# Edge stages of a graph network kernel: attribute and weight loads and message stores begun from ACT's queue

## The chip, the cores and the metric

The kernel runs on one core of a Trainium2 chip. The metric is the device time of one launch, in microseconds (us). Six names are used below: PE is TensorE, DVE is VectorE, ACT is ScalarE, POOL is GpSimd, SP is SyncE (it issues transfers and computes nothing), and ACTq or SPq is the sequencer of ACT or SP where it issues a DMA.

## What is computed

Four layers of a graph network over 50,000 nodes with 64 features and 50,000 edges sorted by destination. Each layer is fed with h = relu(layernorm(x)) and its result is added to x. The change touches the edge work of the first two layers:

```python
edge_index = jnp.stack([src, dst])
h = jnp.maximum(_layernorm(x), 0.0)
# layer 0, gated edges
z = jnp.concatenate([h[dst], h[src], edge_attr_64], axis=-1)
m = jax.nn.sigmoid(z @ W_f + b_f) * jax.nn.softplus(z @ W_s + b_s)
m = m * jnp.exp(-edge_weight ** 2 / SIGMA ** 2 / 2.0)[:, None]
x = x + jax.ops.segment_sum(m, dst, num_segments=50000) + h

h = jnp.maximum(_layernorm(x), 0.0)
# layer 1, plain edges
e = jnp.concatenate([h[src], h[dst], edge_weight1], axis=1)
m = jax.nn.relu(e @ W1 + b1) @ W2 + b2
x = x + jax.ops.segment_sum(m, dst, num_segments=50000)
```

Layer 2 (two rounds of attention with five heads) and layer 3 (a normalised sum with batch norm) follow; the change leaves them alone.

## The kernel before

**Stages.** build() runs one stage after the other: setup, node_pass, gated_edges (layer 0), extra_pass, node_pass, plain_edges (layer 1), extra_pass, and then the stages of layers 2 and 3. Each stage is a program per engine, and a barrier stands between stages.

**Blocks.** Both edge stages go over 98 blocks (NB) of 4 tiles (BLK) of 128 edges. blocks() writes out the first 6 blocks (LEAD) and then loops with 4 blocks in each turn (UN). Buffers that transfers fill or empty are rings of 4 (RINGS): z (gathered rows), near, relb, att or aux, and m (messages). Those between engines are mostly pairs.

**What one block needs.** POOL gathers source rows (NearRows.gather, line 817). SP loads, in NearRows.load (lines 821 to 831): the destinations within a window (relb, line 824), four near tiles of node rows (line 828) after it has read four tile numbers into registers (line 825), and prepared rest rows (line 830). Each load waits for z_used of the block four before.

**gated_edges** (lines 875 to 1069), block n:
- SP: near.load(n), then the attribute tile att (line 920), then the message store of block n - 5 (LATE, line 931). The last block has a load of its own (lines 922 to 927).
- DVE, body n: hotT(n) from relb (line 840), the window sums of block n - 4 into acc (line 732), then message(n - 2): softplus (line 1045) and the product into m (line 1052). The product waits for m_out, that the buffer's message of four blocks before is stored.
- PE, body n: turn(n) (transposes and near rows into zTp, lines 851 and 855, and att into aTp, line 960), scatter(n - 2) (line 716), project(n) (lines 971 to 978). turn(n) waits for hotT(n); scatter waits for the message, for ACT's hot and for DVE's additions of the block before it.
- ACT, body n: copies(n) of zTp and aTp (lines 1001 and 1003), gates(n - 1) (lines 1009 to 1019), hot(n - 1) (lines 703 and 707).

**plain_edges** (lines 1072 to 1272), block n:
- SP: near.load(n), the edge weights aux (line 1122), the store of block n - 5 (line 1133).
- DVE, body n: hotT(n), register reads of the windows, digits(n) (lines 1247 and 1248), the additions of block n - 3 (lines 732 and 735), message(n - 1) (line 1254). message waits for mp and for m_out of the ring buffer.
- PE, body n: turn(n), second(n - 1) (line 1163), degrees(n - 1) (line 1170), scatter(n - 2), first_layer(n) (lines 1183 and 1185), which raises u_ready.
- ACT, body n: copy of zTp (line 1213), hot(n - 1), wait for u_ready n + 1, uT(n) (line 1218), for which second(n) waits.

Each engine works its queue in order. need(eng, sem, count) is a wait that is left out when the count is zero or less.

Of the kernel before, what the change touches and what calls it, by code (L numbers as in the profile page):

```python
# [104 lines left out]
def need(eng, sem, count):  # L105

    if not (isinstance(count, int) and count <= 0):
        eng.wait_ge(sem, count)
# [561 lines left out]
                    sp.wait_ge(n_out[k], outs * (groups // 2))  # L670


def blocks(eng, body, lead=LEAD, unroll=UN):

    for n in range(lead):
        body(n, n, 0)
    with eng.Fori(0, (NB - lead) // unroll) as i:
        for u in range(lead, lead + unroll):
            body(i * unroll + u, u, i)


def has(n, least):

    return not (isinstance(n, int) and n < least)
# [190 lines left out]
def gated_edges(nc, io, S):  # L875
# [5 lines left out]
    with Phase(nc) as ctx:  # L881
# [26 lines left out]
        with nc.Block() as block:  # L908
# [4 lines left out]

            @block.sync
            def _(sp):
                def load(n, u):
                    k = u % RINGS
                    near.load(sp, n, u)
                    need(sp, att_used, n - RINGS + 1)
                    sp.dma_start(att[k][:, :, :], io["edge_attr_64"][ds(n * BLK * P, BLK * P), :].rearrange("(b p) c -> p b c", p=P)).then_inc(att_in[k], 32)  # L920

                def load_last(n, u):
                    k, full, r0 = u % RINGS, LAST_E // P, n * BLK * P
                    near.load(sp, n, u)
                    sp.wait_ge(att_used, n - RINGS + 1)
                    sp.dma_start(att[k][:, 0:full, :], io["edge_attr_64"][r0:r0 + full * P, :].rearrange("(b p) c -> p b c", p=P)).then_inc(att_in[k], 16)
                    sp.dma_start(att[k][0:LAST_E - full * P, full, :], io["edge_attr_64"][r0 + full * P:E, :]).then_inc(att_in[k], 16)

                def store(n, u):
                    sp.wait_ge(m_ready, n + 1)  # L930
                    sp.dma_start(m_rows[ds(n, 1)].rearrange("g p b c -> (g p) b c")[:, :, 0:C], m[u % RINGS][:, :, 0:C]).then_inc(m_out[u % RINGS], 16)

                near.store_rest(sp)
                sp.wait_ge(s_blank, 1)
                for n in range(LEAD):
                    load(n, n)
                    if n >= LATE:
                        store(n - LATE, n - LATE)
                with sp.Fori(0, (NB - LEAD) // UN - 1) as i:
                    for u in range(LEAD, LEAD + UN):  # L940
                        load(i * UN + u, u)
                        store(i * UN + u - LATE, u - LATE)
                for n in range(NB - UN, NB):
                    (load if n < NB - 1 else load_last)(n, n)
                    store(n - LATE, n - LATE)
                for n in range(NB - LATE, NB):
                    store(n, n)
                for k in range(RINGS):
                    sp.wait_ge(m_out[k], 16 * len(range(k, NB, RINGS)))

            @block.tensor
            def _(pe):
# [41 lines left out]

            @block.scalar
            def _(act):
                def copies(n, u):
                    k = u % 2
                    act.wait_ge(z_used, n + 1)
                    need(act, pre_ready, n - 1)  # L1000
                    nc.scalar.copy(zT[k][:, :], zTp[:, :]).then_inc(zT_ready, 1)
                    act.wait_ge(att_used, n + 1)
                    nc.scalar.copy(aT[k][:, :], aTp[:, :]).then_inc(aT_ready, 1)

                def gates(n, u):
                    k = u % 2
                    act.wait_ge(pre_ready, n + 1)
                    need(act, m_ready, n - 1)
                    nc.scalar.activation(by_half(ab[k]), pre[k][:, :, 0:2, C:2 * C], ACT.Abs).then_inc(s_step, 1)
                    nc.scalar.activation(by_half(ef[k]), pre[k][:, :, 0:2, 0:C], ACT.Exp, scale=-1.0).then_inc(f_step, 1)  # L1010
                    act.wait_ge(s_step, 2 * n + 1)
                    nc.scalar.activation(ab[k][:, :, :], ab[k][:, :, :], ACT.Exp, scale=-1.0).then_inc(s_step, 1)
                    act.wait_ge(f_step, 2 * n + 1)
                    nc.scalar.activation(ef[k][:, :, :], ef[k][:, :, :], ACT.Ln, bias=1.0).then_inc(f_step, 1)
                    act.wait_ge(s_step, 2 * n + 2)
                    nc.scalar.activation(ln[k][:, :, :], ab[k][:, :, :], ACT.Ln, bias=1.0).then_inc(sg_ready, 1)
                    act.wait_ge(f_step, 2 * n + 2)
                    for t in range(BLK):
                        nc.scalar.activation(sg[k][:, t, :], ef[k][:, t, :], ACT.Exp, scale=-1.0,
                                             bias=S["gate"][:, ds(n * BLK + t, 1)]).then_inc(sg_ready, 1)  # L1020

                def body(n, u, i):
                    copies(n, u)
                    if has(n, 1):
                        gates(n - 1, u + 1)
                        sums.hot(act, n - 1, (u + 1) % 2)
                nc.scalar.preload_act_table_set("natural_log_exp_and_others")
                blocks(act, body)
                gates(NB - 1, NB - 1)
                sums.hot(act, NB - 1, 1)  # L1030

            @block.vector
            def _(dve):
# [38 lines left out]
def plain_edges(nc, io, S):  # L1072
# [6 lines left out]
    with Phase(nc) as ctx:  # L1079
# [27 lines left out]
        with nc.Block() as block:  # L1107
# [4 lines left out]

            @block.sync
            def _(sp):
                ew = io["edge_weight1"].rearrange("n a -> a n")
                ew_rows = ew[0, 0:(NB - 1) * BLK * P].rearrange("(n r h e) -> n r h e", r=2, h=2, e=P)

                def load(n, u):
                    k = u % RINGS
                    near.load(sp, n, u)  # L1120
                    need(sp, u_ready, n - RINGS + 1)
                    sp.dma_start(aux[k][:, :, :], ew_rows[ds(n, 1)].rearrange("n r h e -> (n h) r e")).then_inc(aux_in[k], 32)

                def load_last(n, u):
                    k, r0 = u % RINGS, n * BLK * P
                    near.load(sp, n, u)
                    sp.wait_ge(u_ready, n - RINGS + 1)
                    sp.dma_start(aux[k][:, 0, :], io["edge_weight1"][r0:r0 + 2 * P, :].rearrange("(h e) a -> h (e a)", h=2)).then_inc(aux_in[k], 16)
                    sp.dma_start(aux[k][0:1, 1, 0:LAST_E - 2 * P], ew[:, r0 + 2 * P:E]).then_inc(aux_in[k], 16)

                def store(n, u):
                    sp.wait_ge(m_ready, n + 1)
                    sp.dma_start(m_rows[ds(n, 1)].rearrange("g p b c -> (g p) b c")[:, :, 0:WIDTH], m[u % RINGS][:, :, 0:WIDTH]).then_inc(m_out[u % RINGS], 16)

                near.store_rest(sp)
                sp.wait_ge(s_blank, 1)
                for n in range(LEAD):
                    load(n, n)
                    if n >= LATE:
                        store(n - LATE, n - LATE)  # L1140
                with sp.Fori(0, (NB - LEAD) // UN - 1) as i:
                    for u in range(LEAD, LEAD + UN):
                        load(i * UN + u, u)
                        store(i * UN + u - LATE, u - LATE)
                for n in range(NB - UN, NB):
                    (load if n < NB - 1 else load_last)(n, n)
                    store(n - LATE, n - LATE)
                for n in range(NB - LATE, NB):
                    store(n, n)
                for k in range(RINGS):  # L1150
                    sp.wait_ge(m_out[k], 16 * len(range(k, NB, RINGS)))

            @block.tensor
            def _(pe):
# [51 lines left out]

            @block.scalar
            def _(act):
                def body(n, u, i):
                    k = u % 2  # L1210
                    act.wait_ge(z_used, n + 1)
                    need(act, u_ready, n - 1)
                    nc.scalar.copy(zT[k][:, :], zTp[k][:, :]).then_inc(zT_ready, 1)
                    if has(n, 1):
                        sums.hot(act, n - 1, 1 - k)
                    act.wait_ge(u_ready, n + 1)
                    need(act, mp_ready, n - 1)
                    nc.scalar.activation(uT[k][:, :], uTp[k][:, :], ACT.Relu, bias=S["b1"][:, 0:1]).then_inc(uT_ready, 1)
                blocks(act, body)
                sums.hot(act, NB - 1, 1)  # L1220

            @block.vector
            def _(dve):
# [1072 lines left out]
```

## Time and profile before

| | us |
|---|---|
| median of 3 runs | 6377.15 (6376.19 to 6378.73) |
| the profiled execution, its time | 6375.71 |
| its span, first to last instruction | 6373.9 |
| PE busy | 4337.3 (68%) |
| DVE busy | 3542.3 (56%) |
| ACT busy | 3032.0 (48%) |
| POOL busy | 3108.8 (49%) |
| mean granted clock of PE | 0.852 |

Busy time counts computing instructions; register work, branches and waits are left out, so a queue can be full while its engine counts as idle. SP has no busy time of its own. A line of the timeline gives the start, the length, the engine, the source line, the operation with output and inputs, the count, and in brackets how long the engine had been idle before and what ended that. Where several instructions of a kind follow each other, one line stands for them. The granted clock is a share of TensorE's full 2.4 GHz.

### The profile page before, as it was taken

The page shows a single profiled execution, that of the slowest core. Times are in us where ns is not written, and L with a number is a line of the kernel's source. Part 1 is how long each engine was busy: PE and PEld are TensorE (multiplying, and loading weights), DVE is VectorE, ACT ScalarE, POOL GpSimd, SP SyncE. Part 2 cuts the span into 40 slices and gives each one's busy share as a digit, 9 for nine tenths or more (in the row PEclk, how much of TensorE's full clock was granted, in tenths as well). Part 3 has the DMA queues.
Part 4 walks back from the last instruction along what each step waited for, and adds up shares of the span by engine and source line. Part 5 has one row for each costly group of instructions (what it writes and reads, how often), then busy time and mean ns, then how long its engine had stood idle before and what let it go on. Part 6 is the DMA issues. An engine that isn't in the chain of part 4 may idle for free. (4 is left out here: it accounts for less than half of the span.)

```text
span 6373.9 us, 130410 instructions
## 1 busy us (share of the span) xinstructions
PE 4337.3 (68%) x30675; PEld 3010.0 (47%) x30675; DVE 3542.3 (56%) x7574; ACT 3032.0 (48%) x6332; POOL 3108.8 (49%) x3351
## 2 busy tenths in 40 slices
PE   0079992599942999944885569999168777035564
PEld 0067771377731666623663236666046544035552
DVE  3934447677774222238778932222576688952246
ACT  0379994365643444423771224444057522345547
POOL 0066650566613555513676865554057599047730
PEclk6589995799966999976998989999589899567775
DMA  7556664566657444421324544444123233532223
GB/s 192 153 126 147 146 147 122 122 130 129 129 140 185 109 109 109 109 74 29 70 68 99 128 101 109 109 109 105 49 50 70 65 79 69 126 69 52 53 61 127
DMA packets 1476554, 664.92 MB, mean 104 GB/s; under 512 B 935137, under 2 KB 1427597, under 8 KB 1474674
## 3 DMA queue, kind: packets, MB, share of 16 engines
q1 hardware_dynamic: 1392864, 587.39, 37.1%
q0 software_dynamic: 64256, 65.93, 6.0%
q10 hardware_dynamic: 19320, 10.38, 0.6%
q8 instruction: 34, 0.56, 0.0%
q14 instruction: 80, 0.66, 0.0%
HBM read 393.69 MB, written 269.08 MB: 104 GB/s over the span
## 5 line engine op out<-in xcount | busy, mean ns | idle before, releaser
L817 POOL DMA_INDIRECT z_e<-h_d,src_i x784 | 766.7, 978 | 439.0 <-PE zTp_e L855 248.9
L1529 ACT ACTIVATE leak_l<-tp_l,bcat 128x512 f32<-128x512 f32 x588 | 404.4, 688 | 805.5 <-PE tp_l L1497 801.1
L732 DVE TENSOR_TENSOR acc<-acc,part_e 128x128 f32 x1176 | 337.2, 287 | 557.8 <-PE part_e L716 341.5
L703 ACT ACTIVATE hot_e<-iota_n,rel 128x256 f32<-128x256 f32 x1176 | 500.9, 501 | 237.6 <-PE part_e L716 228.6
L1555 DVE COPY zT_l<-zTp_l 128x512 f32<-128x512 f32 x196 | 135.6, 692 | 846.3 <-PE zTp_l L855 846.3
L716 PE MATMUL part_e<-z_e,hot_e 128*128 128x128 f32 x1568 | 282.2, 354 | 430.1 <-DVE acc L1322 232.0
L817 POOL DMA_INDIRECT z_l<-g_d,src_i x392 | 386.2, 985 | 341.6 <-PE zTp_l L855 247.6
L817 POOL DMA_INDIRECT z_l<-h_d,src_i x392 | 386.4, 986 | 340.8 <-PE zTp_l L855 246.8
L1295 POOL DMA_INDIRECT z_e<-h_d,src_i x392 | 370.8, 946 | 337.6 <-POOLq L85 205.5
L851 PE MATMUL zTp_e<-ident,z_e 128*128 128x128 f32 x784 | 173.2, 303 | 485.2 <-DMA z_e<-rest_d 485.2
L703 ACT ACTIVATE hot_m<-iota_n,rel 128x256 f32<-128x256 f32 x784 | 334.1, 496 | 351.5 <-PE part_m L716 218.7
L716 PEld LDWEIGHTS part_e<-z_e,hot_e 128*128 128x128 f32 x1568 | 260.3, 260 | 452.1 <-DVE acc L1322 232.3
L716 PE MATMUL part_m<-m_m,hot_m 128*128 128x128 f32 x3136 | 413.8, 285 | 82.7 <-DVE acc L732 82.7
L716 PEld LDWEIGHTS part_m<-m_m,hot_m 128*128 128x128 f32 x3136 | 376.6, 191 | 181.0 <-DVE acc L732 170.0
L716 PE MATMUL part_e<-m_e,hot_e 128*128 128x128 f32 x3136 | 391.6, 278 | 16.2 <-DVE acc L732 8.5
L716 PEld LDWEIGHTS part_e<-m_e,hot_e 128*128 128x128 f32 x3136 | 375.0, 193 | 35.0 <-DVE acc L732 19.7
L1486 PE MATMUL alp_l<-leak_l,acat 128*32 128x512 f32 x1960 | 375.8, 600 | 3.3 <-ACT leak_l L1534 3.3
L1497 PE MATMUL tp_l<-zT_l,wcat 128*128 128x256 f32 x1176 | 372.5, 398 | 1.6 <-DVE zT_l L1555 1.6
L732 DVE TENSOR_TENSOR acc<-acc,part_m 128x138 f32 x784 | 234.6, 299 | 211.3 <-issue 101.7
L1497 PE MATMUL tp_l<-zT_l,wswap_l 128*128 128x256 f32 x1176 | 351.3, 380 | 0.0
L851 PEld LDWEIGHTS zTp_e<-ident,z_e 128*128 128x128 f32 x784 | 79.1, 141 | 569.5 <-issue 557.9
L1534 ACT ACTIVATE leak_l<-tp_l,bcat 128x256 f32<-128x256 f32 x784 | 307.7, 475 | 72.5 <-PE tp_l L1503 72.5
(346 smaller groups left out, 11089.2 us busy)
## 6 DMA issues: line engine op xcount, KB each, us to landing
near_e<-near_d SPq DMA_DIRECT2D x784, 64.0 KB
near_l<-near_d SPq DMA_DIRECT2D x784, 64.0 KB, 1.9
h_d<-h SPq DMA_DIRECT2D x84, 448.0 KB, 4.1
near_d<-h SPq DMA_DIRECT2D x84, 448.0 KB, 4.5
m_d<-m_m SPq DMA_DIRECT2D x196, 138.0 KB
relb_e<-rel_d SPq DMA_DIRECT2D x196, 128.0 KB
z_e<-rest_d SPq DMA_DIRECT2D x196, 128.0 KB
relb_l<-rel_d SPq DMA_DIRECT2D x196, 128.0 KB, 3.3
```

The costliest lines, as they stand in the source:

```text
L703: ins = self.nc.scalar.activation(self.hots[k][:, t, :], self.S["iota_n"][:, :], ACT.Abs, scale=-1.0, bias=self.S["rel"][:, ds(n * BLK + t ...
L716: mm = self.nc.tensor.matmul(self.parts[t // 2][:, t % 2, w, :], self.hots[k][:, t, w * P:(w + 1) * P], m[:, t, :], start=True, stop=True)
L732: ins = self.nc.vector.tensor_tensor(x, x, part[:, t % 2, :, 0:x.shape[2]], ALU.add)
L817: self.nc.gpsimd.indirect_dma_start(out=self.z[n % RINGS][:, t, SIDES[t % 2]], out_offset=None, in_=self.table[:, :], in_offset=bass.Indir ...
L851: self.nc.tensor.matmul(zTp[:, t * P:(t + 1) * P], self.z[k][:, t, :], ident[:, :], start=(t == 0), stop=False, is_transpose=True, skip_gr ...
L1295: nc.gpsimd.indirect_dma_start(out=z[k][:, t, 0:C], out_offset=None, in_=S["h_d"][:, :], in_offset=bass.IndirectOffsetOnAxis(ap=S["src_i"] ...
L1486: mm = nc.tensor.matmul(alp[at:at + STRIP, :], acat[:, q, :], leak[k][:, q, :], start=(q in (0, 1, 2)), stop=(q not in (0, 2)))
L1497: mm = nc.tensor.matmul(by_side(tp[q])[:, side], left[:, q, :], by_side(zT[k])[:, side], start=True, stop=True)
L1529: nc.scalar.activation(leak[u % 2][:, q, :], tp[q][:, :], ACT.Relu, bias=bcat[:, 0, q:q + 1], scale=1.0 - SLOPE).then_inc(leak_ready, 1)
L1534: nc.scalar.activation(by_side(leak[u % 2][:, 3 + q, :])[:, side], tp[3 + side][:, q * 2 * P:(q + 1) * 2 * P].rearrange("p (r e) -> p r e" ...
L1555: nc.vector.tensor_copy(zT[k][:, :], zTp[k][:, :]).then_inc(zT_ready, 1)
```

## The change

In both edge stages SP's program is cut to near.store_rest and near.load of every block. The load of att or aux and the store of m move to ACT's program. ACT waits for s_blank, issues the loads of blocks 0 to 3, and then in body n issues the load of block n + 4 and the store of block n - 5. In gated_edges both stand between copies(n) and gates(n - 1); in plain_edges they stand at the end of the body, after uT. The last five stores and the final waits for m_out stand at the end of ACT's program. blocks() gets a tail of blocks that are written out, so that the last load can be its own.

```diff
-def blocks(eng, body, lead=LEAD, unroll=UN):
+def blocks(eng, body, lead=LEAD, unroll=UN, tail=0):
...
-    with eng.Fori(0, (NB - lead) // unroll) as i:
+    with eng.Fori(0, (NB - lead - tail) // unroll) as i:
...
+    for n in range(NB - tail, NB):
+        body(n, n, 0, True)
...
@@ gated_edges, sync
                 near.store_rest(sp)
-                sp.wait_ge(s_blank, 1)
                 for n in range(LEAD):
-                    load(n, n)
-                    if n >= LATE:
-                        store(n - LATE, n - LATE)
-                with sp.Fori(0, (NB - LEAD) // UN - 1) as i:
+                    near.load(sp, n, n)
+                with sp.Fori(0, (NB - LEAD) // UN) as i:
                     for u in range(LEAD, LEAD + UN):
-                        load(i * UN + u, u)
-                        store(i * UN + u - LATE, u - LATE)
...
+                        near.load(sp, i * UN + u, u)
@@ gated_edges, scalar
+                def load(n, u):
+                    k = u % RINGS
+                    need(act, att_used, n - RINGS + 1)
+                    act.dma_start(att[k][:, :, :], io["edge_attr_64"][ds(n * BLK * P, BLK * P), :].rearrange("(b p) c -> p b c", p=P)).then_inc(att_in[k], 32)
...
+                def store(n, u):
+                    act.wait_ge(m_ready, n + 1)
+                    act.dma_start(m_rows[ds(n, 1)].rearrange("g p b c -> (g p) b c")[:, :, 0:C], m[u % RINGS][:, :, 0:C]).then_inc(m_out[u % RINGS], 16)
...
-                def body(n, u, i):
+                def ahead(n, u):
+                    (load_last if isinstance(n, int) and n == NB - 1 else load)(n, u)
+
+                def body(n, u, i, last=False):
                     copies(n, u)
+                    if not (last and n + RINGS >= NB):
+                        ahead(n + RINGS, u + RINGS)
+                    if has(n, LATE):
+                        store(n - LATE, u + UN - LATE)
                     if has(n, 1):
                         gates(n - 1, u + 1)
                         sums.hot(act, n - 1, (u + 1) % 2)
                 nc.scalar.preload_act_table_set("natural_log_exp_and_others")
-                blocks(act, body)
+                act.wait_ge(s_blank, 1)
+                for n in range(RINGS):
+                    load(n, n)
+                blocks(act, body, tail=2 * UN)
                 gates(NB - 1, NB - 1)
                 sums.hot(act, NB - 1, 1)
+                for n in range(NB - LATE, NB):
+                    store(n, n)
+                for k in range(RINGS):
+                    act.wait_ge(m_out[k], 16 * len(range(k, NB, RINGS)))
@@ plain_edges, scalar
                     act.wait_ge(u_ready, n + 1)
                     need(act, mp_ready, n - 1)
                     nc.scalar.activation(uT[k][:, :], uTp[k][:, :], ACT.Relu, bias=S["b1"][:, 0:1]).then_inc(uT_ready, 1)
-                blocks(act, body)
+                    if not (last and n + RINGS >= NB):
+                        ahead(n + RINGS, u + RINGS)
+                    if has(n, LATE):
+                        store(n - LATE, u + UN - LATE)
+                act.wait_ge(s_blank, 1)
+                for n in range(RINGS):
+                    load(n, n)
+                blocks(act, body, tail=2 * UN)
```

The sync part of plain_edges changes as that of gated_edges does. Its load on ACT waits for u_ready n - 3 and fills aux, and its store takes 65 columns of m.

## Rows read from the trace of the kernel before

**Rows 1.** Busy time by stage: us, busy (instructions) of each engine, PEclk, DMA share, GB/s.

```profile
345.00:982.00 637.00, 618.79 (x5488) 482.75 (x5488) 286.35 (x878) 580.24 (x1568) 380.40 (x387) 0.99 0.62 141
...
1188.00:1812.00 624.00, 615.58 (x4896) 443.11 (x4897) 473.83 (x1854) 364.52 (x686) 377.24 (x388) 0.98 0.61 124
```

**Rows 2.** Waits from 400 to 900 us: engine, line, awaited: total us, times, longest.

```profile
PEld part_e L716 <- DVE acc L732: 17.2, 39, 0.6
```

**Rows 3.** SP's queue in time, gated_edges: start us, us, engine, line, operation.

```profile
604.27 0.35 SPq L824 DMA_DIRECT2D relb_e<-rel_d  x1
...
609.08 0.44 SPq L920 DMA_DIRECT2D att_e<-in_edge_attr_dram  x1
...
609.79 0.41 SPq L931 DMA_DIRECT2D m_d<-m_e  x1
...
610.48 0.35 SPq L824 DMA_DIRECT2D relb_e<-rel_d  x1
```

**Rows 4.** One tile's instructions up to 610.4 us: count: ns min/median/max, first and last start.

```profile
L824 SPq DMA_DIRECT2D relb_e<-rel_d x43: 345/346/459, 341.6 to 604.3; - x43
...
L1001 ACT COPY zT_e<-zTp_e x41: 566/586/587, 351.3 to 606.2; 128x512 f32<-128x512 f32 x41
```

**Rows 5.** ACT, DVE and PE in time, gated_edges; in brackets idle before.

```profile
600.24 0.38 ACT L1003 COPY aT_e<-aTp_e 128x256 f32<-128x256 f32 x1
...
600.51 0.40 ACT L1009 ACTIVATE ab_e<-pre_e 128x256 f32<-128x256 f32 x1
...
603.22 0.43 DVE L1052 TENSOR_TENSOR m_e<-ln_e,sg_e 128x256 f32<-128x256 f32 x1 [0.61 <-ACT sg_e L1019]
...
613.00 0.63 PEld L716 LDWEIGHTS part_e<-m_e,hot_e 128*128 128x128 f32 x5 [0.60 <-DVE acc L732]
```

**Rows 6.** DMA issues on ACT's queue: one in attention_logits, and a kind in set-up.

```profile
2603.92 0.26 ACTq L1522 DMA_DIRECT2D al_d<-logit_l  x1
...
L370 ACTq DMA_DIRECT2D att_row<-in_L_gnn_att_dram x6: 447/528/720, 37.0 to 71.0; - x6
```

**Rows 7.** All engines in time, plain_edges.

```profile
1501.40 0.92 DVE L840 TENSOR_SCALAR hotT_e<-relb_e,iota_p 128x512 f32<-128x512 bf16 x2 [0.16 <-issue]
...
1503.82 0.44 PE L851 MATMUL zTp_e<-ident,z_e 128*128 128x128 f32 x2
...
1503.93 0.48 ACT L1218 ACTIVATE uT_e<-uTp_e,b 128x256 f32<-128x256 f32 x1 [1.02 <-PE uTp_e L1185]
...
1505.36 0.30 SPq L1122 DMA_DIRECT2D aux_e<-in_edge_weight_dram  x1
...
1505.84 0.42 SPq L1133 DMA_DIRECT2D m_d<-m_e  x1
...
1506.06 0.15 DVE L735 TENSOR_TENSOR deg_in<-deg_in,part_e 128x2 f32 x1
...
1506.77 1.92 PEld L716 LDWEIGHTS part_e<-m_e,hot_e 128*128 128x128 f32 x16
...
1507.19 0.42 DVE L1254 TENSOR_TENSOR m_e<-mp_e,b1b 128x256 f32<-128x256 f32 x1
...
1507.53 0.89 DVE L840 TENSOR_SCALAR hotT_e<-relb_e,iota_p 128x512 f32<-128x512 bf16 x2
```

**Rows 8.** One tile's instructions in plain_edges, up to 1501 and 1504.5 us.

```profile
L1254 DVE TENSOR_TENSOR m_e<-mp_e,b1b x49: 416/419/426, 1203.9 to 1500.8; 128x256 f32<-128x256 f32 x49
...
L1133 SPq DMA_DIRECT2D m_d<-m_e x47: 415/417/418, 1216.4 to 1499.8; - x47
...
L1218 ACT ACTIVATE uT_e<-uTp_e,b x50: 474/476/478, 1199.4 to 1503.9; 128x256 f32<-128x256 f32 x50
```

**Rows 9.** DMA issues: line, count, KB each, median us from issue to landing.

```profile
g_d<-gout_a SPq DMA_DIRECT2D x98, 128.0 KB, 2.0
```

**Rows 10.** The last edge stage, copied_edges: a window, and one scatter on PE.

```profile
5700.00:6100.00 400.00, 234.47 (x1280) 216.25 (x1280) 92.16 (x320) 219.94 (x399) 302.64 (x320) 0.77 0.26 53
...
5910.35 3.07 PE L716 MATMUL part_e<-z_e,hot_e 128*128 128x128 f32 x16 [2.93 <-ACT hot_e L707]
```

More of the change, by code:

```diff
@@ L915, in _ @@
             def _(sp):
[L916 to L931, printed above, removed]
                 near.store_rest(sp)
-                sp.wait_ge(s_blank, 1)
                 for n in range(LEAD):
-                    load(n, n)
-                    if n >= LATE:
-                        store(n - LATE, n - LATE)
-                with sp.Fori(0, (NB - LEAD) // UN - 1) as i:
+                    near.load(sp, n, n)
+                with sp.Fori(0, (NB - LEAD) // UN) as i:
                     for u in range(LEAD, LEAD + UN):
-                        load(i * UN + u, u)
-                        store(i * UN + u - LATE, u - LATE)
[L943 to L949, printed above, removed]
+                        near.load(sp, i * UN + u, u)
             @block.tensor
@@ L996, in _, with load_last @@
             def _(act):
+                def load(n, u):
+                    k = u % RINGS
+                    need(act, att_used, n - RINGS + 1)
+                    act.dma_start(att[k][:, :, :], io["edge_attr_64"][ds(n * BLK * P, BLK * P), :].rearrange("(b p) c -> p b c", p=P)).then_inc(att_in[k], 32)
+                def load_last(n, u):
+                    k, full, r0 = u % RINGS, LAST_E // P, n * BLK * P
+                    act.wait_ge(att_used, n - RINGS + 1)
+                    act.dma_start(att[k][:, 0:full, :], io["edge_attr_64"][r0:r0 + full * P, :].rearrange("(b p) c -> p b c", p=P)).then_inc(att_in[k], 16)
+                    act.dma_start(att[k][0:LAST_E - full * P, full, :], io["edge_attr_64"][r0 + full * P:E, :]).then_inc(att_in[k], 16)
+                def store(n, u):
+                    act.wait_ge(m_ready, n + 1)
+                    act.dma_start(m_rows[ds(n, 1)].rearrange("g p b c -> (g p) b c")[:, :, 0:C], m[u % RINGS][:, :, 0:C]).then_inc(m_out[u % RINGS], 16)
                 def copies(n, u):
@@ L1114, in _ @@
             def _(sp):
[L1115 to L1133, printed above, removed]
                 near.store_rest(sp)
-                sp.wait_ge(s_blank, 1)
                 for n in range(LEAD):
[L1138 to L1141, printed above, removed]
+                    near.load(sp, n, n)
+                with sp.Fori(0, (NB - LEAD) // UN) as i:
                     for u in range(LEAD, LEAD + UN):
[L1143 to L1151, printed above, removed]
+                        near.load(sp, i * UN + u, u)
             @block.tensor
@@ L1208, in _, with load, load_last, store @@
             def _(act):
-                def body(n, u, i):
+                ew = io["edge_weight1"].rearrange("n a -> a n")
+                ew_rows = ew[0, 0:(NB - 1) * BLK * P].rearrange("(n r h e) -> n r h e", r=2, h=2, e=P)
+                def load(n, u):
+                    k = u % RINGS
+                    need(act, u_ready, n - RINGS + 1)
+                    act.dma_start(aux[k][:, :, :], ew_rows[ds(n, 1)].rearrange("n r h e -> (n h) r e")).then_inc(aux_in[k], 32)
+                def load_last(n, u):
+                    k, r0 = u % RINGS, n * BLK * P
+                    act.wait_ge(u_ready, n - RINGS + 1)
+                    act.dma_start(aux[k][:, 0, :], io["edge_weight1"][r0:r0 + 2 * P, :].rearrange("(h e) a -> h (e a)", h=2)).then_inc(aux_in[k], 16)
+                    act.dma_start(aux[k][0:1, 1, 0:LAST_E - 2 * P], ew[:, r0 + 2 * P:E]).then_inc(aux_in[k], 16)
+                def store(n, u):
+                    act.wait_ge(m_ready, n + 1)
+                    act.dma_start(m_rows[ds(n, 1)].rearrange("g p b c -> (g p) b c")[:, :, 0:WIDTH], m[u % RINGS][:, :, 0:WIDTH]).then_inc(m_out[u % RINGS], 16)
+                def ahead(n, u):
+                    (load_last if isinstance(n, int) and n == NB - 1 else load)(n, u)
+                def body(n, u, i, last=False):
                     k = u % 2
@@ L1218, in body @@
                     nc.scalar.activation(uT[k][:, :], uTp[k][:, :], ACT.Relu, bias=S["b1"][:, 0:1]).then_inc(uT_ready, 1)
-                blocks(act, body)
+                    if not (last and n + RINGS >= NB):
[6 more added lines that the diff above has]
+                blocks(act, body, tail=2 * UN)
                 sums.hot(act, NB - 1, 1)
+                for n in range(NB - LATE, NB):
+                    store(n, n)
+                for k in range(RINGS):
+                    act.wait_ge(m_out[k], 16 * len(range(k, NB, RINGS)))
             @block.vector
```

## The prediction, written before the changed kernel ran

> **What bounds the kernel now.** The change touches two stages, gated_edges (about 345 to 982 us) and plain_edges (about 1188 to 1812 us), each 98 blocks of 512 edges. I read busy time by stage first [rows 1]: TensorE is busy 618.79 of 637 us and 615.58 of 624 us at a granted clock of 0.99 and 0.98, so both stages run at PE's pace, 637 / 98 = 6.5 us a block in one and 624 / 98 = 6.4 in the other with their ramps. Inside them the period is (606.2 - 351.3) / 40 = 6.37 us [rows 4] and (1503.9 - 1199.4) / 49 = 6.21 us [rows 8].
>
> Then the waits of the gated stage from 400 to 900 us [rows 2]. PE waits for VectorE's additions (17.2 us in 39 waits, every second block) and for no DMA. ACT has next to no slack here: 580.24 us busy of 637 [rows 1].
>
> Then the queue of SP [rows 3]. It is solid: row-index load at 604.27, the next at 610.48, one block in 6.21 us, issues and register work without a gap. That looks like a bound. The counts say otherwise [rows 4]: when SP issued the 43rd row-index load (604.3 us), PE was in its 41st turn, whose copy on ACT starts at 606.2. What SP issues is used two blocks, some 12 us, later. SP is busy, not late.
>
> **Part 1, gated_edges: two issues move into ACT's path.** Per block SP loses the attribute load and the message store, and ACT does them in body between copies(n) and gates(n-1), 98 times each. No new wait holds: the load waits for att_used n+1, which copies(n) has just waited for, and store(n-5) waits for a message that gates(n-1) needs anyway. But the issues take the sequencer. On SP they take 0.44 and 0.41 us, and from the start of the one to the first issue of the next block (609.08 to 610.48) it is 1.40 us, register instructions included [rows 3]. ACT's own issues stand between 0.26 us (four rows) and 0.72 (the longest of a 128-row kind in set-up) [rows 6], so two cost 0.7 to 1.7 us with register work; I take 1.3, from SP's row for the same transfers. Of this a bit is hidden: the copy aT starts at 600.24 and the first gate activation at 600.51 [rows 5], and the sequencer can issue while the copy runs (0.27 us until the next may start). So everything that ACT makes after its copies comes about 1.1 us later.
>
> Who waits for it: DVE's message(n-1) waits for the last gate, then DVE makes hotT, then adds window sums, and PE's scatter(n-1) waits for the first two additions: at 613.00 PE had already stood 0.60 us for them [rows 5]. Scatter, project and the next turn follow on PE, and then ACT copies again. This loop (ACT, DVE, PE, ACT) takes two blocks, 2 x 6.37 = 12.7 us, and in half of its blocks has no slack. It gets 1.1 us longer, so a block gets 0.55 us longer: 97 x 0.55 = **+53 us** (bounds: 0.4 us of delay that slack hides in part, +15; 1.7 us, +85). If the work that ACT does were simply the sum (580.24 / 98 = 5.9 us busy, plus 1.3), the period would be 7.2 us and the cost 81, inside the same bounds. The m_out wait of DVE stays covered: the store begins about 0.7 us after the load, lands 2.0 us later [rows 9], and message(n-1) comes 2.71 us after the first gate activation (600.51 to 603.22 in the trace), by my delays over 1 us after the landing.
>
> **Part 2, plain_edges: a wait that was long past becomes a loop.** ACT has slack here: before uT it idles 1.02 us for PE, and after uT at 1503.93 nothing of ACT is due until PE's next turn is done, 2 us later [rows 7]. Issuing the weight load and the store (0.30 and 0.42 us) by itself costs nothing. What counts is when the store comes. The new order on ACT in body n is: copy, hot, wait for u_ready n+1 (the end of PE's first_layer(n)), uT, load(n+4), store(n-5). DVE's message(n-1), in DVE body n, writes the ring buffer of block n-5 and waits for just that store. Before, SP was far ahead: at the 49th message (1500.8 us) 47 stores were out and the 45th was needed [rows 8]. Now the needed one is issued after first_layer(n), while DVE would have run message(n-1) right after PE's second(n-1), some 3 us before that. And behind message(n-1) on DVE's queue stands hot(n+1), for which PE's turn(n+1) waits, and turn(n+1) is the very next thing on PE after first_layer(n). No deadlock, but a loop over one block:
> - first_layer(n) done, uT starts (1503.93 in the trace). The store's issue starts 0.7 us later: 0.2 us of register work, then 0.48 us from weight load to store (1505.36 to 1505.84) [rows 7].
> - It lands 2.0 us after its issue (128 KB to memory, 98 of them) [rows 9]; bounds 1.5 and 3.3 us.
> - message to the end of hotT: 1507.19 to 1507.53 + 0.89 = 1.23 us, 1.5 at a loop's edge [rows 7]; with 0.2 us for two semaphores, 1.5.
> - So the turn starts 4.2 us after uT starts, where it now starts at 1503.82, 0.1 us before it.
> - From the turn to the next uT PE works without a gap: one period, 6.2, plus the 0.1. To this come DVE's additions, now late: from hotT's start to the second addition's end 1501.40 to 1506.21 = 4.8 us; PE reaches its scatter 2.95 us after the turn starts (1503.82 to 1506.77), that is 3.95 after hotT started. PE waits 0.9 us [rows 7].
> - Period at the full clock: 4.2 + 6.3 + 0.9 = 11.4 us instead of 6.21, **+5.2**.
> - TensorE's clock. With 4.2 us of idle PE in every block it won't stay at 2.4 GHz. In the last edge stage PE is busy 234.47 of 400 us and is granted 0.77; after 2.93 us idle 16 scatter matmuls took 3.07 us there [rows 10], against 1.92 for the loads of the same 16 here [rows 7]. I expect such a stretch at 1.2 GHz at the start of each block, 1 to 1.7 us lost in turn, second and degrees, of which the 0.9 us in which PE waits for DVE anyway hides a part: +0.7 (bounds 0 and +2.5).
>
> So 12.1 us a block. It starts with message 4, 93 blocks with a turn behind them: 93 x 5.9 = **+549 us**. Bounds: landing 1.5 and no clock loss gives 10.9 us, +436; landing 3.3, or 2.5 of clock loss, gives about 13.8, +705.
>
> **What is removed.** SP gets 1.3 us a block back and waits for z_used instead: worth nothing, since its loads had 12 us to spare. Ramps: the first blocks of each stage get their loads 1.3 us a block sooner, within 2 us in all. Tails: the last five stores are issued after the last hot; they take 5 x 0.5 us and 2.0 to land, 4.5 us, beside the last scatter (about 2 us on PE) and its additions on DVE: 0 to 3 us a stage.
>
> **A rule weighed.** SP's row is one solid run of issues in 6.21 us. The Trainium skill, "Perfetto Trace Analysis", section "DMA Optimizations", advises balancing DMAs over the engines that can issue them when the issuing engine looks busy, and loads on one engine with stores on another. By it this change would help; that is the third rival. Against it speaks "DMA: Bandwidth & Descriptors", section "Issuing engines are not separate DMA queues": starting DMAs from several engines saves only sequencer time. The counts side with the second.
>
> **The sum.** Profiled execution 6375.7 us (span 6373.9) + 53 + 549 = 6978; the median of the runs is 1.4 us higher, so **6980 us**.
>
> **Rivals.**
> 1. Only ACT's path counts (the loop in plain_edges is not there, because the store needed is an older one than I read, or lands in time): +53 and the ramps, 6430 us. For it: ACT has 2 us of slack there. Against: the count in finish/message, 16 x r with r the block's turn of the ring, asks for block n-5. 7%.
> 2. The loop, and PE at 1.2 GHz for the whole stage: the block's 6.2 us of PE become about 10 (3.07 / 1.92 = 1.6 times), in which DVE's late additions are hidden, and the waits stay 4.2, with some 0.6 for the transitions: 14.8 us; 93 x 8.6 = 800, 7230 us with the gated stage's share. For it: 4.2 us of idle PE is longer than the 2.93 of rows 10. Against: 0.77 in the last edge stage with PE busy only 59%. 7%.
> 3. The other side: SP's solid queue is what holds PE. Then its relief removes at most what PE idles in the two stages, 637 - 618.79 = 18.2 and 624 - 615.58 = 8.4 us [rows 1]: 6377 - 27 = 6350 us. It decides if near rows arrive just as the turn wants them. Against: two blocks' distance, and no PE wait on a DMA [rows 2, 4]. 3%.
> 4. The transfers move without any effect (store lands before the message, ACT's issues run beside its activations): within 0.2%, 6377 us. 2%.
>
> **Chances and range.** My forecast 81%, rivals 7, 7, 3, 2. 0.2% (13 us) is about what a measurement of this kernel can tell from no change. Faster 3%, same 2%, slower 95%. The forecast's own bounds are 6375.7 + 15 + 436 = 6827 and 6375.7 + 85 + 705 = 7166; the ends are unlikely together, and rivals 1 and 2 lie outside and stay out: 6820 to 7150.
>
> **What would show it.** plain_edges: DVE's m_e waits for a DMA m_d<-m_e or stands idle some 4 us each block; PE's zTp_e L851 waits for DVE hotT_e; period near 12 us, PE busy near 60%, granted clock below 0.9; the stage 1170 us long. gated_edges: 0.8 to 1.1 us idle on ACT between aT_e and ab_e with two ACTq issues in it, DVE's wait for ACT grown, PE's wait for DVE additions grown from 0.2 to 0.8 us a block, stage about 690 us, clock still 1. The other stages unchanged. It would be wrong if in plain_edges the store landed before DVE wants its buffer, or if an issue on ACT took much less or more than on SP.

## The result and the profile after

The changed kernel takes 7126.27 us (median, 7118.13 to 7132.22) against 6376.64 us (6372.15 to 6380.33) for the kernel before beside it: 1.1175 times, with an interval of 1.1163 to 1.1187, or +750 us. The profiled execution spans 7118.1 us where it spanned 6373.9, +744.

Where the microseconds lie, by the copies of zTp on ACT, 98 in each of the two stages: count, ns min/median/max, first and last start. Before:

```profile
L1001 ACT COPY zT_e<-zTp_e x98: 566/587/587, 351.3 to 968.9; 128x512 f32<-128x512 f32 x98
L1213 ACT COPY zT_e<-zTp_e x98: 586/587/588, 1196.4 to 1797.6; 128x512 f32<-128x512 f32 x98
```

After:

```profile
L990 ACT COPY zT_e<-zTp_e x98: 566/586/587, 355.6 to 1035.3; 128x512 f32<-128x512 f32 x98
L1206 ACT COPY zT_e<-zTp_e x98: 586/586/587, 1268.9 to 2539.2; 128x512 f32<-128x512 f32 x98
```

Gated_edges: 617.6 to 679.7 us, +62. Plain_edges: 601.2 to 1270.3, +669. The other 13 us lie ahead of the first copy (4), between the two stages' copies (6) and behind the last (3).

Busy time by stage, the columns of [rows 1], for gated_edges, plain_edges and the middle of plain_edges:

```profile
350.00:1052.00 702.00, 630.27 (x5479) 490.96 (x5480) 280.80 (x877) 586.10 (x1568) 367.03 (x386) 0.97 0.52 127
1232.00:2562.00 1330.00, 871.24 (x4901) 601.57 (x4901) 474.20 (x1891) 364.20 (x686) 382.27 (x411) 0.75 0.25 59
1400.00:2400.00 1000.00, 666.32 (x3695) 460.55 (x3696) 353.25 (x1406) 274.58 (x517) 279.43 (x296) 0.75 0.24 58
```

PE is idle a third of plain_edges, and its busy time there is 871 us for the matmuls that took 616 [rows 1]; the granted clock is 0.75. So there are two things to explain: idle time and clock.

Waits in plain_edges from 1400 to 2400 us (awaited: total us, times, longest):

```profile
ACT zT_e L1206 <- PE zTp_e L857: 555.2, 74, 8.3
DVE m_e L1258 <- DMA m_d<-m_e: 552.2, 74, 8.1
PEld zTp_e L853 <- DVE hotT_e L842: 369.9, 74, 5.7
PE zTp_e L853 <- DVE hotT_e L842: 336.4, 74, 5.3
```

Each of the four stands once in every block, and a block takes 1000 / 74 = 13.5 us. DVE's wait for the store and PE's wait for DVE are new. ACT's wait for PE was there before, but it was 1.5 us a block (1250 to 1750 us) and is 7.5 now:

```profile
ACT zT_e L1213 <- PE zTp_e L855: 117.7, 81, 1.5
```

DVE waits for the store, PE for DVE, ACT for PE, and ACT is also what issues the store: a loop. One turn of it in time, all engines (the kinds of line of [rows 7]):

```profile
1902.41 0.47 ACT L1211 ACTIVATE uT_e<-uTp_e,b 128x256 f32<-128x256 f32 x1 [2.53 <-PE uTp_e L1157]
1902.56 0.25 ACTq L1187 DMA_DIRECT2D aux_e<-in_edge_weight_dram  x1
1902.98 0.42 ACTq L1197 DMA_DIRECT2D m_d<-m_e  x1
1905.57 0.42 DVE L1258 TENSOR_TENSOR m_e<-mp_e,b1b 128x256 f32<-128x256 f32 x1 [7.77 <-DMA m_d<-m_e]
1906.19 0.88 DVE L842 TENSOR_SCALAR hotT_e<-relb_e,iota_p 128x512 f32<-128x512 bf16 x2 [0.19 <-issue]
...
1907.12 0.69 PE L853 MATMUL zTp_e<-ident,z_e 128*128 128x128 f32 x2 [4.76 <-DVE hotT_e L842]
...
1907.74 1.12 PE L857 MATMUL zTp_e<-hotT_e,near_e 128*64 128x128 f32 x8
...
1911.48 1.51 PE L1142 MATMUL count_e<-hot_hi_e,hot_lo_e 128*128 128x392 bf16 x4
...
1912.79 2.19 PE L718 MATMUL part_e<-m_e,hot_e 128*128 128x128 f32 x16
...
1916.24 0.47 ACT L1211 ACTIVATE uT_e<-uTp_e,b 128x256 f32<-128x256 f32 x1 [2.30 <-PE uTp_e L1157]
```

From uT to the store's issue it is 0.57 us, from there to the message 2.59, and to the turn 1.55: 4.71 together. PE then works 9.12 us to the next uT; this block is a little longer than the mean. The same block in two stretches, from the turn up to the scatter and from the scatter on:

```profile
1907.00:1912.70 5.70, 5.58 (x28) 3.67 (x29) 3.60 (x17) 2.04 (x5) 1.33 (x2) 0.50 0.10 17
1912.70:1916.00 3.30, 3.30 (x23) 2.58 (x22) 0.00 (x0) 1.20 (x2) 2.44 (x3) 0.91 0.53 126
```

Turn, second and degrees run at a granted clock of 0.50, which is 1.2 GHz, behind 4.76 us in which PE stood still; scatter and first_layer run near the full clock.

Gated_edges, waits from 450 to 950 us:

```profile
DVE m_e L1055 <- DMA m_d<-m_e: 63.0, 72, 1.1
PEld part_e L718 <- DVE acc L734: 54.9, 36, 2.0
...
ACT ab_e L998 <- issue: 32.7, 54, 0.8
```

PE's wait for the additions was 17.2 us in 39 waits [rows 2] and is 54.9 in 36. ACT's idle time ahead of its first gate is there, as forecast. The first line was not forecast: DVE's product waits for the store here too, in nearly every block. Before, in the same window, the product waited in the same place for the last gate:

```profile
DVE m_e L1052 <- ACT sg_e L1019: 48.8, 79, 0.6
```

So 48.8 / 79 = 0.62 us a block has become 63.0 / 72 = 0.88, and only the difference is new. Two blocks in time:

```profile
650.58 0.34 SPq L826 DMA_DIRECT2D relb_e<-rel_d  x1
...
650.94 0.41 ACTq L974 DMA_DIRECT2D att_e<-in_edge_attr_dram  x1
650.98 0.38 ACT L992 COPY aT_e<-aTp_e 128x256 f32<-128x256 f32 x1
651.59 0.40 ACTq L984 DMA_DIRECT2D m_d<-m_e  x1
...
652.18 0.39 ACT L998 ACTIVATE ab_e<-pre_e 128x256 f32<-128x256 f32 x1 [0.83 <-issue]
...
654.88 0.66 PE L857 MATMUL zTp_e<-hotT_e,near_e 128*64 128x128 f32 x8
655.31 0.42 DVE L1055 TENSOR_TENSOR m_e<-ln_e,sg_e 128x256 f32<-128x256 f32 x1 [1.03 <-DMA m_d<-m_e]
...
657.06 0.41 ACTq L974 DMA_DIRECT2D att_e<-in_edge_attr_dram  x1
657.29 0.57 ACT L990 COPY zT_e<-zTp_e 128x512 f32<-128x512 f32 x1
...
657.71 0.40 ACTq L984 DMA_DIRECT2D m_d<-m_e  x1
657.76 0.38 ACT L992 COPY aT_e<-aTp_e 128x256 f32<-128x256 f32 x1
...
658.22 0.38 ACT L998 ACTIVATE ab_e<-pre_e 128x256 f32<-128x256 f32 x1
...
661.00 0.42 DVE L1055 TENSOR_TENSOR m_e<-ln_e,sg_e 128x256 f32<-128x256 f32 x1 [0.69 <-DMA m_d<-m_e]
```

From aT's start to ab's it was 0.27 us [rows 5]; now it is 1.20 in the first block and 0.46 in the second, where the load's issue (657.06) comes before the copies (657.29) that stand ahead of it in the program.

That the transfers did move to ACT's queue shows in the DMA queues (packets, MB, share), before

```profile
q10 hardware_dynamic: 19320, 10.38, 0.6%
```

and after:

```profile
q10 hardware_dynamic: 174980, 49.29, 3.0%
```

### The profile page after: what moved, and what is told of

The parts are those of the page before. It is cut to its first block and busy times, and to the rows that moved or that the text cites. A ratio compares the mean times of both kernels' runs of the same rounds, so it can differ in the third digit from the quotient of the medians.

```text
span 7118.1 us, 130284 instructions
## 1 busy us (share of the span) xinstructions
PE 4600.5 (65%) x30675; PEld 3173.4 (45%) x30675; DVE 3531.1 (50%) x7574; ACT 3037.4 (43%) x6332; POOL 3086.2 (43%) x3351
## 5 line engine op out<-in xcount | busy, mean ns | idle before, releaser
L819 POOL DMA_INDIRECT z_e<-h_d,src_i x784 | 744.1, 949 | 1167.0 <-PE zTp_e L857 977.1
L853 PE MATMUL zTp_e<-ident,z_e 128*128 128x128 f32 x784 | 219.5, 372 | 907.3 <-DMA z_e<-rest_d 491.1
L853 PEld LDWEIGHTS zTp_e<-ident,z_e 128*128 128x128 f32 x784 | 95.5, 171 | 1012.6 <-issue 543.0
L1299 POOL DMA_INDIRECT z_e<-h_d,src_i x392 | 370.8, 946 | 337.7 <-POOLq L85 205.8
L718 PE MATMUL part_e<-m_e,hot_e 128*128 128x128 f32 x3136 | 423.8, 292 | 71.2 <-DVE acc L734 65.6
L718 PEld LDWEIGHTS part_e<-m_e,hot_e 128*128 128x128 f32 x3136 | 418.5, 209 | 100.5 <-DVE acc L734 70.8
L1258 DVE TENSOR_TENSOR m_e<-mp_e,b1b 128x256 f32<-128x256 f32 x98 | 41.6, 425 | 697.5 <-DMA m_d<-m_e 688.9
L1206 ACT COPY zT_e<-zTp_e 128x512 f32<-128x512 f32 x98 | 57.4, 586 | 751.1 <-PE zTp_e L857 751.1
```

The lines of the kernel that those rows point to most:

```text
L718: mm = self.nc.tensor.matmul(self.parts[t // 2][:, t % 2, w, :], self.hots[k][:, t, w * P:(w + 1) * P], m[:, t, :], start=True, stop=True)
L819: self.nc.gpsimd.indirect_dma_start(out=self.z[n % RINGS][:, t, SIDES[t % 2]], out_offset=None, in_=self.table[:, :], in_offset=bass.Indir ...
L853: self.nc.tensor.matmul(zTp[:, t * P:(t + 1) * P], self.z[k][:, t, :], ident[:, :], start=(t == 0), stop=False, is_transpose=True, skip_gr ...
L1299: nc.gpsimd.indirect_dma_start(out=z[k][:, t, 0:C], out_offset=None, in_=S["h_d"][:, :], in_offset=bass.IndirectOffsetOnAxis(ap=S["src_i"] ...
```

## The experiments

My theory: the loss is the loop uT, store, message, hotT, turn, plus ACT's path in gated_edges. The rivals: ACT's issuing as such, SP's relief, and the share of the clock.

**One stage at a time.** First gated_edges alone is changed (e1), then plain_edges alone (e2). The other stage's function is that of before.

> gated_edges as changed, plain_edges as before. If the two stages add up as the profile after the change says, the gated stage gives its own share back alone: the stage 66 us longer (626 to 692 us), total 6377 + 70 = 6447 us. If part of that stage's loss came from anything that plain_edges left behind, it would be off by more than 10 us.

> plain_edges as changed, gated_edges as before. Theory (store, landing, message, hotT, turn as one loop of one block): 13.57 us a block, the stage 675 us longer, total about 7052 us. Rival (the SP queue of the gated stage or its transfers carry over): less than 7030 or more than 7075 us.

Measured: 6436.73 us, 1.009 (1.0073 to 1.0107), +58; and 7049.92, 1.1053 (1.103 to 1.1075), +672. The first is 10 us under its expectation, just at the limit that was set. The sum is 730, with both stages changed it is 750. In the traces the two stages do add: the zTp copies span 677.9 us in the one and 1269.3 in the other, within 2 us of after. The three intervals (some 11, 14 and 8 us either way) nearly allow 20 us, and no run decides what it is.

**The store one block earlier, plain_edges (e3b).** ACT still issues everything at the same place; the store lags 4 blocks instead of 5.

```diff
 def plain_edges(...)
+    LATE = 4
```

> As plain only, but ACT stores the message of block n - 4 instead of n - 5 at the end of body n. The message of block n - 1 then waits for a store that was issued one body earlier. Theory (only the moment at which the store is issued costs): it lands about 3.2 us after uT(n - 1) starts, where the message comes 3.3 us after it, so the loop is gone and the stage is back at 6.2 to 6.4 us a block: 6375 to 6400 us in all, granted clock near 1. Rival (the issues on ACT, or ACT's queue as such, cost the time): ACT issues the same transfers in the same place, so 7000 us or more. Second rival (landing is 1 us later under load): 6.9 to 7.5 us a block, 6440 to 6500 us.

Measured: 6384.14 us, 1.0009 (1.0 to 1.0019). From 1250 to 1750 us:

```profile
1250.00:1750.00 500.00, 500.00 (x4010) 359.47 (x4008) 389.27 (x1523) 298.39 (x561) 314.99 (x322) 1.00 0.55 127
```

PE has no gap and the full clock; DVE's wait for the store is down to 6.7 us in 18 blocks of 80. The message of block n - 1 now waits for a store that was issued one body earlier, and that takes 666 of the 672 us away. So the moment at which the awaited store is issued was the cause; issuing from ACT as such costs 12 us at most here, by the interval.

**What the clock's share is (e4).** The loop of e2 stays, and PE's idle time is filled: eight matmuls into a bank of uTp that first_layer overwrites, ahead of each turn. This is extra work, and the output doesn't depend on it.

```diff
+                    if has(n, 5):
+                        need(pe, uT_ready, n - 1)
+                        for _ in range(8):
+                            nc.tensor.matmul(uTp[u % 2][:, :], S["w1b"][:, :], S["iota_n"][:, :], start=True, stop=True, skip_group_check=True)
                     near.turn(
```

> As plain only, with 8 more matmuls of 128 x 128 by 256 columns per block on PE ahead of each turn, where PE waits for hotT anyway; their result is overwritten. If the clock takes its share of the 13.57 us a block (turn, second and degrees at 1.2 GHz, about 1.7 us a block beyond what DVE's late additions hide), filling the wait holds 2.4 GHz: 11.9 us a block, some 160 us less than plain only, about 6890 us, granted clock near 1, though PE does more work. If the clock costs nothing (all of it is hidden behind DVE's additions), the time is the same as plain only, or longer by the fill that does not fit the wait.

Measured: 6887.03 us, 1.0797 (1.0776 to 1.0819): more work, and 163 us less than e2's 7049.92. Window, wait and a few lines in time:

```profile
1400.00:2200.00 800.00, 709.42 (x4514) 509.93 (x4512) 325.84 (x1295) 253.24 (x477) 265.42 (x273) 1.00 0.28 68
...
DVE m_e L1261 <- DMA m_d<-m_e: 385.1, 69, 5.9
...
1903.31 0.47 ACT L1214 ACTIVATE uT_e<-uTp_e,b 128x256 f32<-128x256 f32 x1 [2.02 <-PE uTp_e L1160]
...
1903.94 0.42 ACTq L1200 DMA_DIRECT2D m_d<-m_e  x1
1906.37 0.42 DVE L1261 TENSOR_TENSOR m_e<-mp_e,b1b 128x256 f32<-128x256 f32 x1 [5.53 <-DMA m_d<-m_e]
...
1907.64 0.44 PE L853 MATMUL zTp_e<-ident,z_e 128*128 128x128 f32 x2 [0.72 <-DVE hotT_e L842]
```

The clock is 1.00 in this window, the loop is intact, and its period is 800 / 69 = 11.6 us. So the loop at the full clock costs 11.6 - 6.2 = 5.4 us a block, and the clock 163 / 93 = 1.75 more. Together they are 7.15 us, and 93 x 7.15 = 665 of the 672 us.

**The store at another place in ACT's body, plain_edges (e8).** It stands right after the copy of zTp, still 5 blocks late.

```diff
                     nc.scalar.copy(zT[k][:, :], zTp[k][:, :]).then_inc(zT_ready, 1)
+                    if has(n, LATE):
+                        store(n - LATE, u + UN - LATE)
...
-                    if has(n, LATE):
-                        store(n - LATE, u + UN - LATE)
                 act.wait_ge(s_blank, 1)
```

> plain_edges as changed, but ACT issues the store of block n - 5 right after the copy of zTp, ahead of hot, instead of behind uT; the weight load stays behind uT; gated_edges as before. The loop is then: turn(n) done, copy, store issued 0.3 us after it, landed and message 2.6 us later, hotT 1.3 to 1.5, turn(n + 1) at 4.4 us after turn(n) ended, and 1.95 us of turn: 6.4 us a block. It touches PE's own 6.2 us, and DVE's additions come late against PE by what is left of 0.9 us, about 6.7 us a block, clock near 1: 6377 + 93 x 0.5 = 6425 us (6400 to 6450). Rival (ACT's queue costs a fixed price per store, wherever it is issued): about 7050 us as plain only.

Measured: 6507.47 us, 1.0207 (1.0191 to 1.0223). The direction holds, +132 in place of +672. The size was missed, 6400 to 6450 had been expected. One turn of the loop:

```profile
1599.59 0.33 SPq L826 DMA_DIRECT2D relb_e<-rel_d  x1
...
1599.73 0.42 ACTq L1196 DMA_DIRECT2D m_d<-m_e  x1
...
1603.49 0.42 DVE L1257 TENSOR_TENSOR m_e<-mp_e,b1b 128x256 f32<-128x256 f32 x1 [1.17 <-DMA m_d<-m_e]
...
1604.84 0.44 PE L853 MATMUL zTp_e<-ident,z_e 128*128 128x128 f32 x2
...
1607.08 0.43 ACTq L1196 DMA_DIRECT2D m_d<-m_e  x1
```

From issue to message it is 3.76 us, not 2.59. The loop of store, message, turn and zTp's copy is 1607.08 - 1599.73 = 7.35 us there, and its clock is 1.00 (1400 to 1900 us). That SP's load, begun 0.14 us before, lengthens the store is argued, not shown; no run moved that load alone.

**Gated_edges: the path and the wait apart.** All three change gated_edges alone. First both transfers on ACT with the store one block earlier, LATE = 4 (e5); then, with LATE 5, the load on ACT and the store back on SP (e6), and the store on ACT and the load back on SP (e6b).

> As gated only, but ACT stores the message of block n - 4 instead of n - 5, so that DVE's product finds its buffer free one body earlier. Theory one (two causes: ACT's activations start later, and DVE's product waits 0.3 to 0.4 us beyond the last gate for the store to land): the wait of m_e for the DMA goes, 0.35 us in each arc of the loop over two blocks, 0.18 us a block and 17 us in all, and PE's waits get short enough for the clock to stay up; 6405 to 6420 us. Theory two, that of the prediction (only the delay of ACT counts): as gated only, 6437 us.

> Only the attribute load of gated_edges moves to ACT; the store stays on SP, plain_edges as before. ACT's sequencer is held 0.65 us instead of 1.3 between copies and gates, of which 0.2 is hidden; no landing wait. By the loop over two blocks: 0.45 / 2 = 0.2 us a block, 6377 + 22 = 6400 us. If the store and its landing are what costs, 6377 to 6385. If ACT is the bound by the sum of its work, 6377 + 60.

> Only the store of gated_edges moves to ACT; the attribute load stays on SP, plain_edges as before. The same 0.65 us on ACT, and the store is issued 0.6 us earlier than in gated only, so it lands before the last gate: 6400 us as load only. If the landing counts even then, 6415 or more, with a wait of m_e for the DMA in the profile.

Measured: 6417.16 us, 1.0063 (1.0046 to 1.008), with no wait for the store left and a clock of 1.00 from 450 to 950 us; 6385.93, 1.0015 (1.0005 to 1.0024); 6398.36, 1.0033 (1.002 to 1.0046), the wait for the store still there (58.2 us in 75). So of the 58 us ACT's two issues make 41, and the wait for the store about 18. The load alone makes 9.5, where 22 had been expected: its trace has at most 0.2 us of idle time ahead of ab_e, where two issues made up to 0.8. The store alone came out as expected (6400), but with a wait that was not: its store was to land before the last gate. The parts don't add (9.5 + 22 against 58). That two issues in a row outlast the copies and one hardly does fits these idle times; it is argued from them.

**Both issues behind ACT's work for the block (e7).** They stand after hot(n - 1), in gated_edges alone, LATE 5.

```diff
                     copies(n, u)
-                    if not (last and n + RINGS >= NB):
-                        ahead(n + RINGS, u + RINGS)
-                    if has(n, LATE):
-                        store(n - LATE, u + UN - LATE)
                     if has(n, 1):
                         gates(n - 1, u + 1)
                         sums.hot(act, n - 1, (u + 1) % 2)
+                    if not (last and n + RINGS >= NB):
+                        ahead(n + RINGS, u + RINGS)
+                    if has(n, LATE):
+                        store(n - LATE, u + UN - LATE)
```

> As gated only, but ACT issues load and store at the end of its body, behind the long Relu over hot (1.06 us), instead of between copies and gates. The sequencer then issues while ACT computes and while it waits for PE's turn; what is not covered is at most 1.3 - 0.96 - 0.4 us. Theory (the place of the issues in ACT's order costs, not the issues themselves): 6377 to 6390 us, no wait of m_e for the DMA. Rival (ACT has no room for 1.3 us more of sequencer time in a block): 6430 us or more.

Measured: 6674.11 us, 1.0468 (1.0451 to 1.0485), +298, far from the 6377 to 6390 that I expected. I had again counted the store as covered. The product of block n - 1 needs gates(n - 1) and the store of n - 5, and both stand in the same ACT body; now 2.8 us of hot lie between them. The trace:

```profile
700.27 0.40 ACTq L984 DMA_DIRECT2D m_d<-m_e  x1
...
702.96 0.42 DVE L1055 TENSOR_TENSOR m_e<-ln_e,sg_e 128x256 f32<-128x256 f32 x1 [5.47 <-DMA m_d<-m_e]
...
705.79 3.78 PE L718 MATMUL part_e<-m_e,hot_e 128*128 128x128 f32 x16 [4.70 <-DVE acc L734]
```

It is a loop through the store again, closed in every second block. The slow clock comes back too (0.86 from 500 to 1100 us), here in the scatter: 3.78 us for 16 matmuls that took 1.95 at the full clock. The number alone would also fit the rival, that ACT has no room for two issues (6430 us or more). With the same order and LATE = 4 (e7b) the two part:

> As gated at the end of ACT's body, but the store is that of block n - 4 instead of n - 5. The product of DVE belongs to the gates of the same ACT body, so with n - 5 it waited for a store behind it (5.5 us in one block of two); with n - 4 the store it needs was issued one body before. Theory: both causes of the gated stage are gone, the landing wait and the later activations: 6377 to 6392 us, no wait of m_e for the DMA. Rival (1.3 us more of sequencer time per block on ACT costs wherever it stands): 6417 us as with n - 4 between copies and gates, or more.

Measured: 6372.7 us, 0.9996 (0.9987 to 1.0006). The wait for the store is down to 2.6 us in 4 blocks (400 to 900 us). Both costs of gated_edges are gone with both transfers on ACT, and the rival with them.

**A better version?** The additions on DVE are what PE waits for in gated_edges. First the kernel before with its window numbers read into registers a block ahead of the additions (e9), then both stages repaired on ACT, as in e3b and e7b, and with that early read (e12).

```diff
                     if has(n, 4):
-                        sums.add(dve, n - 4, sums.windows(dve, n - 4))
+                        sums.add(dve, n - 4, los if los is not None else sums.windows(dve, n - 4))
+                    if has(n, 3) and u + 1 != LEAD and u + 1 != LEAD + UN:
+                        early[u + 1] = sums.windows(dve, n - 3)
```

> The kernel before, with one edit in gated_edges on DVE: where blocks are written out one behind the other, the window numbers for the next block's additions are read ahead of the wait for the gates, in time in which DVE is idle, instead of behind hotT. DVE idles 0.8 us for these reads on the path product, hotT, additions, scatter. Theory (that path closes the loop over two blocks in half of the blocks): in three of four blocks the additions come 0.8 us sooner and PE's 0.22 us a block of waiting for them mostly goes: 98 x 0.15 to 0.22 = 15 to 21 us less, 6356 to 6362 us. If PE alone were the bound, nothing changes: 6377 us.

> The changed kernel with both stages repaired: in both stages the store lags 4 blocks instead of 5 (LATE 4), in gated_edges both issues stand after hot(n - 1), and DVE reads the window numbers for its additions one block sooner. My theory (the loss is the loop through the store plus ACT's path, and nothing in the fact that ACT issues): the parts add, 6376 + 8 (plain, e3b, 6384 against 6378) - 3 (gated, e7b, 6373 against 6376) - 6 (the early reads, e9) = 6375, between 6365 and 6385, within 0.2% of before; no wait of DVE for an m_d<-m_e transfer in either stage; granted clock 0.99 or more from 450 to 950 and from 1250 to 1750 us. The rival (SP's relief is worth something once the loop is gone): below 6360. Another rival (both stages on ACT disturb each other as they seemed to in after, 750 against 58 + 672): above 6390.

Measured: 6370.74 us, 0.999 (0.9981 to 1.0); and 6382.95, 1.0005 (0.9996 to 1.0015). In the first, PE's wait fell from 17.2 us [rows 2] to 12.2 and its busy share stayed (492.55 of 500 us against 492.08): it is 5 us faster where 15 to 21 were expected, at the edge of what can be told from no change. The second has both stages on ACT, within 0.2% of before and inside the expected 6365 to 6385. So the two stages on ACT don't disturb each other by an amount that shows. One detail was missed: DVE still waits for a store for 7.2 us in each of two windows of 500 us. No gain from SP's relief shows. No version beat the kernel before by more than can be measured.

## Why the prediction was right, and where it was not

- **What bounds.** Right: PE's pace, with SP busy and not late. Run e12 takes SP's work away without a loop and gains nothing. By the Trainium skill, "DMA: Bandwidth & Descriptors", "Issuing engines are not separate DMA queues", moving issues saves only sequencer time; run e12 agrees, with 1.0005 (0.9996 to 1.0015).
- **Part 1, ACT's path, +53.** Mechanism and place right: the 41 us that e5 leaves go when the issues stand behind hot (e7b). The size is 41 and not 53: in the two blocks shown the issues delay the gates by 0.93 us and by 0.19, not by 1.1 in both.
- **Part 1, "the m_out wait of DVE stays covered".** Wrong. DVE waits 63.0 us in 72 blocks for the store, which costs about 18 us (e1 against e5). The failing number is the landing, 2.0 us taken from another store's row [rows 9]: here the product starts 3.72 and 3.29 us after the store's issue. That the stage came out near the forecast, +58 for +53, is luck: one term was too high and another was missing.
- **Part 2, the loop.** Its members and their order are those of the trace, and e3b shows that it is the cause. Sizes, forecast and measured: uT to store 0.7 and 0.57; store to message 2.0 (with a semaphore 2.1) and 2.59; uT to turn 4.2 and 4.71. At the full clock the period was to be 11.4 and e4 has 11.6; its uT to turn is 4.33 us. One sign was wrong by the forecast's own sum: DVE was to stand idle some 4 us a block, and stands 552.2 / 74 = 7.5; 4.2 was PE's wait, which is 336.4 / 74 = 4.5.
- **Part 2, the clock, +0.7.** The term that was mis-sized: 1.75 by e4. The place was right: turn, second and degrees run at 1.2 GHz (1.12 us for 8 near-row matmuls against 0.66 in gated_edges of the same trace), and the scatter is near full speed. What it costs was not: PE is busy 666.32 / 74 = 9.0 us a block against 6.2, so 2.8 us are lost and not 1 to 1.7. The 1 us that doesn't reach the time is taken to lie where PE would else wait for DVE's late additions, as forecast; in e4, at the full clock, its weight loads wait 58.6 us in 68 blocks for them. 93 x (1.75 - 0.7) = 98 us of the 123 that separate 549 from 672. The bound, 2.5, held.
- **The upper bound.** By the forecast's own terms a landing of 3.3 gives 13.4 us a block and a clock loss of 2.5 gives 13.9; its "about 13.8" is neither, and it allows for one of the two at a time. The block took 13.5 with both terms up.
- **The rest.** SP's loads wait for z_used at no cost, as said. Ramps and tails were held to a few us; the traces differ by 13 us outside the two spans of copies, and no run says how much of that is the change.
- **The rivals.** Only ACT's path (6430) fell with e2; 1.2 GHz for the whole stage (7230) fell with the trace, where the mean is 0.75 and the scatter is near full speed; SP as the bound fell with e3b and e12; no effect at all fell with the result. The total of 6980 was 146 us low: 98 of clock, about 25 more in plain_edges' loop, 5 in gated_edges, and the 20 us open above.

## What to carry to other kernels

Before a store moves to a compute engine's queue, write down which store the next writer of that buffer awaits, and what that engine itself must wait for ahead of issuing it; if the path from there leads back to the same engine, the transfer's whole latency is in every block. One block of lag made the difference between +672 us and +6 (0 to 12), with the same issues on the same engine. Price such a loop with the lower clock too: here PE idled 4.5 us in every 13.5, and the granted clock fell to 0.75. And take the store's landing from a stage as full of transfers as the one it will run in, not from a quiet one.

## What was not expected of the hardware

- **The landing of one kind of store is not one number.** From issue to the message behind it: 2.59 us in plain_edges, 2.43 with filled PE, 2.69 and 2.38 in e7, but 3.29 and 3.72 in gated_edges and 3.76 in e8. The DMA share alone doesn't order them: it was 0.24 in plain_edges and 0.54 in gated_edges, but 0.40 in e7 and 0.43 in e8. What the long ones have in common is a load that SP began 0.14 us (e8) or about 1.0 us (gated_edges) before; in e7 SP's last one began 1.46 and 1.83 us before. The cause stays open.
- **Added matmuls can be cheaper than idle time.** 93 times eight added matmuls took 163 us off a loop that stayed, with a clock of 1.00 instead of 0.75.
- **ACT's sequencer begins a DMA ahead of copies that precede it in the program.** 657.06 against 657.29, while the engine still worked on the block before. One issue behind a copy cost 9.5 us in 98 blocks, though it lasts 0.41.
